# Expert stage's attention: probabilities turned two heads at a time, values multiplied in 64 by 64 quadrants

### What does this kernel compute?

```python
# c: (8, 512, 256), the mixture's output; 8 segments of L = 64 tokens, H = 8 heads of 64
def _L0_attn_ref(x, Wq, Wk, Wv, betas, Wo):
    ...
    def step(carry, inp):
        mem, z = carry
        q_s, k_s, v_s = inp
        sq = jax.nn.elu(q_s) + 1.0
        att_mem = sq @ mem / (sq @ z)
        sk = jax.nn.elu(k_s) + 1.0
        mem = mem + jnp.einsum('bhlk,bhlv->bhkv', sk, v_s)
        z = z + sk.sum(axis=-2, keepdims=True).transpose(0, 1, 3, 2)
        att_dot = jax.nn.softmax(jnp.einsum('bhik,bhjk->bhij', q_s, k_s) * scale, axis=-1)
        att = att_dot @ v_s
        att = gate * att_mem + (1.0 - gate) * att
        return ((mem, z), att)
    ...
    return out @ Wo
```

### Which lines change?

- `prob` holds eight blocks of probabilities without an offset. One transpose turns two neighbouring blocks, which are two heads of the same parity, so four transposes take the place of eight. Rows of the result are keys: head 2i on partitions 0 to 63, head 2i+1 on 64 to 127; columns are queries, segment 0 and then segment 1.
- The whole results are copied to `pT`, half by ScalarE and half by VectorE, in place of diagonal quadrants.
- The product is done in 64 by 64 quadrants: 16 of them per tile in place of 8 products over 128 partitions. Where head and segment lie on different halves of the partitions, it takes the values from `vother`, a copy of the values with the halves of the partitions exchanged, which ScalarE makes with two more activations per tile.
- The exponentials and the reciprocals of the row sums are one instruction each in place of two.
- The outputs go to two PSUM banks (5 and 6), so the product waits for the reading of the memory outputs out of bank 5, and the next tile's scores wait for the outputs to be read. Two memsets at the start are gone.

```diff
@@ -110,15 +110,16 @@
         kT = sb("kT", [P, 2, NC, P])
         ktok = sb("ktok", [P, 2, NC * P])
         vtok = sb("vtok", [P, 2, NH, VA])
+        vother = sb("vother", [P, 2, NC, DH])
         neg = sb("neg", [P, 2, NC * P])
         sqT = sb("sqT", [P, 2, NC, P])
         sk = sb("sk", [P, 2, NC * P])
         mem = sb("mem", [P, NSEG, NC, VA])
         xres = sb("xres", [P, 2, D])
         shifted = sb("shifted", [P, 2, 4, SEG])
-        prob = sb("prob", [P, NH + 1, SEG])
-        rs9 = sb("rs9", [P, 2, NH + 1])
-        pT = sb("pT", [P, NH, P])
+        prob = sb("prob", [P, NH, SEG])
+        rs9 = sb("rs9", [P, 2, NH])
+        pT = sb("pT", [P, NC, P])
         att = sb("att", [P, 2, NC * P])
         attm = sb("attm", [P, 2, NC * P])
         attT = sb("attT", [P, NC, P])
@@ -136,7 +137,7 @@
         s_ps = ps[:, 4:6, 0:256].rearrange("p a (c k) -> p a c k", k=SEG)
         am_ps = [ps[:, 4 + par, 0:NC * VA].rearrange("p (c v) -> p c v", v=VA) for par in range(2)]
         u_ps = [ps[:, 6 + s, 0:NC * VA].rearrange("p (c v) -> p c v", v=VA) for s in range(2)]
-        pT_ps = ps[:, 4:6].rearrange("p a (h q) -> p (a h) q", q=P)
+        pT_ps = ps[:, 4:6, 0:2 * P].rearrange("p a (m q) -> p a m q", q=P)
 
         ld_route, ld_sw, ld_sw2, ld_w = sem("ld_route"), sem("ld_sw"), sem("ld_sw2"), sem("ld_w")
         ld_xs = [sem("ld_xs0"), sem("ld_xs1"), sem("ld_xs2")]
@@ -255,8 +256,6 @@
         @block.gpsimd
         def _(pool):
             g = nc.gpsimd
-            g.memset(pT[:], 0.0).then_inc(clear_ok, 1)
-            g.memset(prob[:], 0.0).then_inc(clear_ok, 1)
             g.memset(vtok[:], 1.0).then_inc(clear_ok, 1)
             g.memset(mem[:, 0, :, 0:DH], 0.0).then_inc(clear_ok, 1)
             g.memset(mem[:, 0, :, DH:VA], 1.0 / DH).then_inc(clear_ok, 1)
@@ -308,11 +307,16 @@
             def values(T):
                 act.wait_ge(v_mm, T + 1)
                 if T == 0:
-                    act.wait_ge(clear_ok, 5)
+                    act.wait_ge(clear_ok, 3)
                 if T >= 2:
                     act.wait_ge(u_mm, T - 1)
                     act.wait_ge(pv_mm, T - 1)
-                a.activation(vtok[:, T % 2, :, 0:DH], ps[:, 7].rearrange("p (h v) -> p h v", v=DH), ACT.Copy).then_inc(v_ev, 1)
+                a.activation(vtok[:, T % 2, :, 0:DH], ps[:, 7].rearrange("p (h v) -> p h v", v=DH), ACT.Copy)
+                for r in range(2):
+                    to, frm = slice(64 * r, 64 * r + 64), slice(64 - 64 * r, 128 - 64 * r)
+                    ins = a.activation(vother[to, T % 2].rearrange("p (a m) v -> p a m v", a=2),
+                                       ps[frm, 7].rearrange("p (m r a v) -> p a m r v", m=2, r=2, a=2)[:, :, :, r], ACT.Copy)
+                ins.then_inc(v_ev, 1)
 
             def turned_keys(T):
                 act.wait_ge(kT_mm, T + 1)
@@ -327,16 +331,13 @@
                 if T:
                     act.wait_ge(sum_ok, T)
                     act.wait_ge(pT_mm, T)
-                for s in range(2):
-                    r = slice(64 * s, 64 * s + 64)
-                    ins = a.activation(prob[r, s:s + NH], shifted[r].rearrange("p a c k -> p (a c) k"), ACT.Exp, scale=DH ** -0.5)
-                ins.then_inc(p_ok, 1)
+                a.activation(prob[:], shifted[:].rearrange("p a c k -> p (a c) k"), ACT.Exp, scale=DH ** -0.5).then_inc(p_ok, 1)
 
             def turned_probabilities(T):
                 act.wait_ge(pT_mm, T + 1)
                 if T:
                     act.wait_ge(pv_mm, T)
-                a.activation(pT[0:64, :, 0:64], pT_ps[0:64, :, 0:64], ACT.Copy).then_inc(pT_a, 1)
+                a.activation(pT[:, 0:2], pT_ps[:, 0], ACT.Copy).then_inc(pT_a, 1)
 
             def turned_outputs(T):
                 act.wait_ge(aT_mm, T + 1)
@@ -508,15 +509,13 @@
                 dve.wait_ge(sum_ok, T + 1)
                 if T >= 2:
                     dve.wait_ge(att_ok, 5 * (T - 2) + PV_READ)
-                for s in range(2):
-                    r = slice(64 * s, 64 * s + 64)
-                    ch.mark(v.reciprocal(rsum[r, T % 2], rs9[r, T % 2, s:s + NH].rearrange("p (a c) -> p a c", a=2)))
+                ch.mark(v.reciprocal(rsum[:, T % 2], rs9[:, T % 2].rearrange("p (a c) -> p a c", a=2)))
 
             def turned_probabilities(T):
                 dve.wait_ge(pT_mm, T + 1)
                 if T:
                     dve.wait_ge(pv_mm, T)
-                v.tensor_copy(pT[64:128, :, 64:128], pT_ps[64:128, :, 64:128]).then_inc(pT_v, 1)
+                v.tensor_copy(pT[:, 2:4], pT_ps[:, 1]).then_inc(pT_v, 1)
 
             def memory(T):
                 t = T % NT
@@ -527,7 +526,7 @@
                     if n:
                         dve.wait_ge(mem_ok, done)
                     elif T == 0:
-                        dve.wait_ge(clear_ok, 5)
+                        dve.wait_ge(clear_ok, 3)
                     else:
                         dve.wait_ge(am_mm, T)
                     v.tensor_tensor(mem[:, n + 1], mem[:, n], u_ps[s], ALU.add).then_inc(mem_ok, 1)
@@ -550,9 +549,9 @@
                 dve.wait_ge(pv_mm, T + 1)
                 if T >= 2:
                     dve.wait_ge(aT_mm, T - 1)
-                o = att[:, T % 2].rearrange("p (h v) -> p h v", v=DH)
-                v.tensor_tensor(o, ps[:, 6].rearrange("p (h v) -> p h v", v=DH),
-                                rsum[:, T % 2].rearrange("p a c -> p (a c)").unsqueeze(2).broadcast_to([P, NH, DH]), ALU.mult).then_inc(att_ok, 1)
+                o = att[:, T % 2].rearrange("p (i r v) -> p i r v", r=2, v=DH)
+                v.tensor_tensor(o, ps[:, 5:7, 0:NC * DH].rearrange("p r (i v) -> p i r v", v=DH),
+                                rsum[:, T % 2].rearrange("p a (m r) -> p (a m) r", r=2).unsqueeze(3).broadcast_to([P, NC, 2, DH]), ALU.mult).then_inc(att_ok, 1)
                 dve.wait_ge(att_ok, 5 * T + PV_READ)
                 v.tensor_tensor(att[:, T % 2], att[:, T % 2], gate1[:], ALU.mult).then_inc(att_ok, 1)
                 dve.wait_ge(att_ok, 5 * T + PV)
@@ -718,7 +717,7 @@
                 pe.wait_ge(q_ev, T + 1)
                 pe.wait_ge(kT_ev, T + 1)
                 if T:
-                    pe.wait_ge(att_ok, 5 * (T - 1) + AM_READ)
+                    pe.wait_ge(att_ok, 5 * (T - 1) + PV_READ)
                 for c in range(NC):
                     for s in range(2):
                         for par in range(2):
@@ -746,8 +745,8 @@
             def turned_probabilities(T):
                 pe.wait_ge(p_ok, T + 1)
                 pe.wait_ge(s_sub, T + 1)
-                for o in range(NH):
-                    ins = te.transpose(pT_ps[:, o], prob[:, o:o + 2].rearrange("p o k -> p (o k)"), ident[:])
+                for i in range(NC):
+                    ins = te.transpose(pT_ps[:, i // 2, i % 2], prob[:, 2 * i:2 * i + 2].rearrange("p o k -> p (o k)"), ident[:])
                 ins.then_inc(pT_mm, 1)
 
             def memory_read(T):
@@ -766,9 +765,15 @@
             def values(T):
                 if T + 1 < TILES:
                     pe.wait_ge(q_ev, T + 2)
-                for h in range(NH):
-                    o = (h % 2) * 4 + h // 2
-                    ins = te.matmul(ps[:, 6, o * DH:(o + 1) * DH], pT[:, o], vtok[:, T % 2, h, 0:DH], start=True, stop=True)
+                pe.wait_ge(att_ok, 5 * T + AM_READ)
+                for i in range(NC):
+                    for s in range(2):
+                        for r in range(2):
+                            h = 4 * (i % 2) + 2 * r + i // 2
+                            keys = slice(64 * r, 64 * r + 64)
+                            rows = vtok[keys, T % 2, h, 0:DH] if r == s else vother[keys, T % 2, i]
+                            ins = te.matmul(ps[64 * s:64 * s + 64, 5 + r, i * DH:(i + 1) * DH], pT[keys, i, 64 * s:64 * s + 64], rows,
+                                            start=True, stop=True)
                 ins.then_inc(pv_mm, 1)
 
             def turned_outputs(T):
```

### What does the profiler show before the change?

The page is one execution under the profiler, slowest core; times in us unless marked ns, Lnnn a source line. Parts: engine busy times, 40 slices in busy tenths (PEclk is TensorE's granted clock), DMA queues, the critical chain, the costliest instruction groups (busy, mean ns, idle before and its releaser), DMA issues. The chain is left out here.

```text
span 3442.6 us, 52953 instructions
## 1 busy us (share of the span) xinstructions
PE 3203.6 (93%) x18600; PEld 1842.5 (54%) x18600; DVE 2122.2 (62%) x6508; ACT 1721.5 (50%) x3315; POOL 559.6 (16%) x698
## 2 busy tenths in 40 slices
PE   7999999999998688889989757999999999999998
PEld 3455555555555433444444434566666666666665
DVE  3243343343346567787865637777777777777783
ACT  2243433434333267556665325566666666666652
POOL 0000000000002234444442212111111111111110
PEclk9999999999999799999999879999999999999999
DMA  4110101101100100000000021000000000001000
GB/s 186 56 57 16 64 31 53 62 34 41 56 13 13 54 36 8 10 15 15 13 10 13 11 85 70 17 24 22 24 27 23 23 24 29 28 29 32 23 23 30
DMA packets 77760, 120.76 MB, mean 35 GB/s; under 512 B 10083, under 2 KB 66088, under 8 KB 72376
## 3 DMA queue, kind: packets, MB, share of 16 engines
q1 hardware_dynamic: 77496, 117.37, 10.0%
HBM read 96.33 MB, written 16.83 MB: 33 GB/s over the span
## 5 line engine op out<-in xcount | busy, mean ns | idle before, releaser
L2604 PE MATMUL wps<-w_wqkv,w_hT 128*128 128x512 f32 x768 | 375.8, 613 | 3.0 <-DMA w_wo<-in_wwo 3.0
L2197 POOL TENSOR_TENSOR w_rn<-w_n,w_mhalf 128x16 f32<-128x16 f32 x64 | 186.4, 2912 | 1006.5 <-DVE w_n L2391 1006.5
L1174 POOL TENSOR_TENSOR b_routs<-b_rins,b_expo 128x4 f32<-128x4 f32 x88 | 90.1, 1026 | 1461.9 <-DVE b_rins L1394 1461.9
L2642 PE MATMUL wps<-w_xnT,w_w 128*128 128x512 f32 (+1 forms) x704 | 317.3, 593 | 2.6 <-DVE w_xnT L2454 1.4
L2225 ACT ACTIVATE w_pr<-w_sm,w_nmx,w_rn 128x256 f32<-128x256 f32 (+1 forms) x512 | 286.8, 566 | 1.1 <-DVE w_nmx L2372 0.3
L636 PE MATMUL ps<-xT,b_late 128*128 128x512 f32 x512 | 247.7, 606 | 4.1 <-DMA rb<-in_eb 4.1
L652 PE MATMUL ps<-hid,b_late 128*128 128x512 f32 x512 | 240.8, 593 | 0.0
L2642 PEld LDWEIGHTS wps<-w_xnT,w_w 128*128 128x128 f32 (+1 forms) x704 | 132.2, 188 | 151.6 <-issue 146.4
L1239 ACT ACTIVATE bb_pr<-ps 128x1024 f32<-128x1024 f32 x128 | 130.4, 1019 | 144.9 <-PE ps L1759 144.4
L292 ACT ACTIVATE hid<-ps,rb 128x512 f32<-128x512 f32 x128 | 88.0, 687 | 228.8 <-PE ps L636 228.5
L2604 PEld LDWEIGHTS wps<-w_wqkv,w_hT 128*128 128x128 f32 x768 | 132.0, 191 | 120.9 <-issue 120.9
(11 more groups left out here) (330 smaller groups left out, 6580.0 us busy)
## 6 DMA issues: line engine op xcount, KB each, us to landing
b_late<-in_ew SPq DMA_DIRECT2D x32, 1024.0 KB, 6.8
w_xa<-xs SPq DMA_DIRECT2D x16, 512.0 KB, 3.9
w_xin<-xs SPq DMA_DIRECT2D x64, 128.0 KB, 4.2
xT<-in_xT SPq DMA_DIRECT2D x8, 512.0 KB, 3.8
xres<-in_x SPq DMA_DIRECT2D x32, 128.0 KB, 2.3
x<-x1t SPq DMA_DIRECT2D x32, 128.0 KB, 1.7
b_mod<-ada SPq DMA_DIRECT2D x16, 256.0 KB, 3.3
xs<-bb_wb SPq DMA_DIRECT2D x8, 512.0 KB, 2.9
```

The source lines that it names most:

```text
L2197: g.tensor_tensor(rn[:, i % 2, t], n2[:, n % 2, 1], mhalf[:], ALU.pow).then_inc(nr_ok, 1)
L2604: ins = te.matmul(to, hT[:, i % 2, k, t * P:(t + 1) * P], wqkv[:, i // B, k, s * 512:(s + 1) * 512], start=(k == 0), stop=(k == KD - 1))
L2642: ins = te.matmul(to[0:n], w1[:, i // B, k, lo:lo + n], xnT[:, k], start=(k == 0), stop=(k == KD - 1))
```

### How long did it take before?

| | us |
|---|---|
| median of three runs | 3441.85 (3438.98 to 3442.88) |
| the profiled execution, its own time | 3444.42 |
| span of the profiled execution | 3442.6 |
| TensorE (PE) busy | 3203.6 (93%) |
| TensorE weight loads (PEld) busy | 1842.5 (54%) |
| VectorE (DVE) busy | 2122.2 (62%) |
| ScalarE (ACT) busy | 1721.5 (50%) |
| GpSimd (POOL) busy | 559.6 (16%) |
| mean granted TensorE clock | 0.966 of full |

### Faster or slower?

Change in run time: -1.3%.

| kernel | median us | range of its runs | ratio to before (95% interval) |
|---|---|---|---|
| before | 3441.77 | 3438.98 to 3442.88 | 1 |
| changed | 3396.47 | 3394.73 to 3397.10 | 0.9869 (0.9852 to 0.9886) |

The change takes 45.3 us off the kernel. (Where the change was described as turning head 2i and head 2i+1, these are numbers in the stored order, even heads first: the two of transpose i are heads 4(i%2) + i//2 and that plus 2 of the reference.) The two profiled executions themselves took 3444.42 and 3396.1 us, 48.3 apart; some 3 us of that are scatter between executions.

A forecast was written before the change was run, and what follows sets the result against it. TensorE was taken to set the pace in the expert stage; product and transposes save 1.68 us per tile, times 27 is 45 us, plus 1 us in the mixed stretch: 3441.85 - 46 = 3396 us, range 3380 to 3414.

The forecast's parts named there:

- The product was to save 1.18 us per tile: Probabilities times values on TensorE: 1.88 us per tile falls to 0.70 as 64 by 64 quadrants, saving 1.18 us.
- The same order of quadrants: Product of probabilities and values: its 32 records run in the quadrant order of the scores, giving 0.70 us per tile.
- The transposes were to save 0.50 us per tile: Transposes of the probabilities on TensorE: eight become four, 1.10 us per tile falls to 0.60, saving 0.50 us.
- The lighter side work: ScalarE and VectorE, below 40 of 100 us in the expert stage: one exponential dropped, no saving counted.
- The mixed stretch behind the expert stage: About five of 32 attention tiles, TensorE busy 69.89 of 100 us: saves 1 us in all, other engines pacing it.
- The added copies of the values across the partitions: Two half-width ScalarE copies of some 0.6 us each fit in the 2.2 us before the transposes of the outputs load.
- The new wait for the memory outputs: Before the product of probabilities and values: the wait ends a whole expert step before the product.
- The rival, that a thinner stream lets the granted clock fall: Expert stage: 100 us of work at half speed takes 200, kernel ends at 3496 us; chance of slower 0.02.

### Why was the prediction right?

Forecast were 3396 us; 3396.47 was measured. The main cause is that TensorE, which is full in the expert stage (99.82 of 100 us busy at full granted clock), got a shorter stream. The product of probabilities and values was 8 full-height products per tile of attention, in which half of each probability operand was zeros; as 16 products of 64 by 64, with all four quadrants of the array in turn, it took 0.62 us per tile in place of 1.73. With that product alone put back to full height the kernel took 3421.59 us, so 25.1 of the 45.3 us are the quadrants'. The total was met more closely than its terms.

- The product was to save 1.18 us per tile, from busy time at the shape of the scores. But busy time counts an overlapping end: from start to start the saving is 1.73 - 0.62 = 1.11 us. And the changes between full height and quadrants cost time that the sum left out: the step ahead grew from 1.72 to 1.81 us, the step behind from 1.77 to 1.82. That leaves 0.97 us, 26.2 over 27 tiles in place of 31.9, and the traces with and without the quadrants differ by 26.0 us in the expert stage. The Trainium skill, TensorEngine Tiling (Array Packing), Key Properties, says that changing the tiling mode drains the engine; the 0.09 us ahead agree, but no run shows a drain as such.
- "The same order of quadrants" was the condition that carried this term. With the same products one quadrant after another the product took 1.47 us and the kernel 3415.06; with two quadrants at a time 0.91 us and 3402.53. With the two diagonal quadrants alone, which need neither the new layout nor the crossed copy, the kernel before took 3426.75 us: only a third of the gain.
- The transposes were to save 0.50 us per tile, 13.5 in all. From start to start they saved 0.44 (0.93 became 0.49), 11.9 over 27 tiles; doing each of the four twice cost the kernel 13.1 us.
- The lighter side work (one exponential in place of two halves, full-height copies half as wide) stood in the sum with nothing, on the ground that ScalarE and VectorE are below 40 of 100 us. This step failed: with it put back alone the kernel took 3402.38 us, 5.9 more. A mean share says nothing of the moment: where the output of a batch element leaves PSUM, TensorE's weight loads wait for ScalarE, 5.7 us before and 3.3 after. Quadrants 25.1, transposes 13.1 and side work 5.9 sum to 44.1 of 45.3, each known to a microsecond or two.
- The mixed stretch behind the expert stage was put at 1 us, since other engines pace it. Between the last product out of the hidden layer and the last output projection the profiled executions took 134.2 us before and 127.7 after, 6.5 less, so it was too low, though two executions can differ by some 3 us. Put back alone, the full-height product brings back 0.7 of it, the side work 1.9, the doubled transposes nothing; where the other 4 us came from stays open.
- The added copies of the values across the partitions were to be free, since they end before the transposes of the outputs (which do not read the values, as the prediction has it, but overwrite the PSUM bank that the copies read). They were free: without them, with the wrong segment's values in the crossed quadrants, the kernel took 3395.33 us. The new wait for the memory outputs, said to end a whole step early, does so in the expert stage (in one tile the outputs are read at 639.95 us and the product starts at 644.12), but in the mixed stretch it cost TensorE 5.6 us in two waits. Waits of TensorE in 1000 to 1190 us, changed kernel:

```profile
PE ps L741 <- DVE x1t L565: 14.8, 5, 7.0
PE ps L713 <- DVE att L553: 10.6, 4, 3.5
...
PE ps L775 <- DVE attm L542: 5.6, 2, 3.8
PE ps L784 <- ACT vother L317: 3.8, 3, 1.6
```

  Before, the first two were 16.2 and 13.1 us, and the third did not exist. The fourth was 1.6 us for the plain copy; without the crossed copy it is 1.6 again and the kernel's time is the same within its scatter.
- The rival, that a thinner stream lets the granted clock fall in the expert stage so that the kernel ends at 3496 us, did not come: the clock was 1.00 in every 50 us from 100 to 1000 us in both kernels.

That the number is so close is luck, because errors cancel. In the expert stage the product's term was 5.9 us too high (31.9 against 26.0) and that of the transposes 1.8 (13.5 against 11.7), the side work 2.8 too low; the mixed stretch was 5.5 too low, and 3 of the 48.3 us between the profiled executions are scatter, since the medians are 45.3 apart. That most of the gain would come from the quadrants and the rest mainly from the transposes, with the granted clock untouched, was not luck.

### What carries over to other kernels?

Where TensorE is full and half of an operand is zeros, as in a block-diagonal product, try 64 by 64 quadrants that leave the zeros out, and turn through all four (0.62 us here; one after another 1.47); a copy of an operand across the partitions, on an engine with slack, was a fair price here for being able to use the two crossed ones. Price such a change from start to start of neighbouring groups in the timeline, not from busy time, which counts interleaved groups twice, and add the steps on both sides, which can grow. And an engine that is 40% busy may still be the one waited for at one spot per batch element: look at what stands directly ahead of the release of a buffer.

### What did the runs show of the hardware?

Each product in float32 left two records in the trace. Thirty-two records of 64 by 64 with 64 columns took 1.47 us quadrant by quadrant, 1.08 us on the two diagonal ones in turn, 0.91 us on two in turn that write the same half of the output partitions, and 0.62 us on all four in turn; sixteen records of full height with 64 columns took 1.73 us. Giving the two diagonal quadrants a PSUM bank each did not change their 1.08 us. A step from full-height products to quadrants cost 0.09 us in each tile, and the full-height step behind the quadrants took 0.05 us longer than behind full-height products of 64 columns. A ScalarE copy of 64 partitions by 256 columns took 0.38 us, as did one of 128 partitions by 256, while 64 by 512 took 0.59 and 128 by 512 took 0.60: in these copies the columns set the time, not the height.
